# Softmax maxima split into fp16 parts behind their transpose, and group loads issued behind the division's transfers

### What does this kernel compute?

```python
h = _ada_norm(x, cond, ln1_g, ln1_b, ada1_w, ada1_b)
q, k, v = (_split_heads(h @ w + b) for w, b in ((wq, bq), (wk, bk), (wv, bv)))
q, k = _apply_rotary(q, sin, cos), _apply_rotary(k, sin, cos)
scores = jnp.einsum('bhqd,bhkd->bhqk', q, k) / np.sqrt(HD)
attn = jax.nn.softmax(jnp.where(mask, scores, -jnp.inf), axis=-1)
x = x + merge_heads(jnp.einsum('bhqk,bhkd->bhqd', attn, v)) @ wo + bo
h = _ada_norm(x, cond, ln2_g, ln2_b, ada2_w, ada2_b)
return x + jax.nn.gelu(h @ ff_w1 + ff_b1, approximate=False) @ ff_w2 + ff_b2
```

### What does the change do?

- Sync engine: in the first unit of a group, the loads of the next group's keys and values are issued behind the two transfers of sums and inverses instead of ahead of them; their own wait on out_copied goes.
- DVE: the row maxima (row_max, fp32) are transposed by TensorE before the split. The split into two fp16 parts is made out of PSUM straight into guard_row, [16, 128] elements for each part, and the copy out of PSUM goes. block_max has two halves, used in turn.
- The maxima run 16 blocks ahead of their unit's end instead of 12, and the transpose stands 4 uses behind the last of them instead of 2 (use 52 of a unit instead of 54).
- TensorE: the transpose has fp32 operands and a result of 16 x 128 instead of fp16 and 32 x 128.

```diff
-        AHEAD = 12
-        AHEAD_OF_GUARD = 2
+        AHEAD = 16
+        AHEAD_OF_GUARD = 4
...
-        block_max = sb("block_max", [P, NR, NQ])
+        block_max = sb("block_max", [P, 2, NR, NQ])
         row_max = sb("row_max", [P, NR])
-        guard = sb("guard", [P, 2, NR], F16)
-        guard_row = sb("guard_row", [2 * NR, 2, P], F16)
+        guard_row = sb("guard_row", [NR, 2, 2, P], F16)
...
                     for n in range(2):
                         sp.dma_start(qst[ROW_GUARD + n:ROW_GUARD + n + 1, par % NSLOT].rearrange("o h (t q) -> o (h t) q", q=P),
-                                     guard_row[n * NR:(n + 1) * NR, par % 2, :]).then_inc(guard_stored[par % 2], 16)
+                                     guard_row[:, par % 2, n, :]).then_inc(guard_stored[par % 2], 16)
...
                         sp.wait_ge(scores_ready, GH * KT * unit)
                         n = u + 2
                         load_queries((it * 2 + n // NQ) % NBG, n % NQ, n % NSLOT)
+                        sums_to_parts(unit - 1)
+                        inverses_to_rows(unit - 1)
                         if u % NQ == 0:
 
-                            sp.wait_ge(out_copied, 2 * unit - 1)
                             load_group((it * 2 + u // NQ + 1) % NBG, (u // NQ + 1) % 2)
                             load_values((it * 2 + u // NQ + 1) % NBG, (u // NQ + 1) % 2)
-                        sums_to_parts(unit - 1)
-                        inverses_to_rows(unit - 1)
                         store_guard(unit, u + 1)
                         store_out(unit - 1, u % 2, (it * 2 + (NQ * NBG + u - 1) // NQ) % NBG, (u - 1) % NQ)
                 sums_to_parts(NU)
...
-                def block_maximum(use, slot, j):
+                def block_maximum(use, slot, par, j):
                     dve.wait_ge(max_scores, START + use + 1)
-                    dve.reduce_max(block_max[:, j // NQ, j % NQ:j % NQ + 1], max_ps[:, slot, :], AX.X).then_inc(max_used, 1)
-
-                def guard_parts(unit, base):
+                    dve.reduce_max(block_max[:, par, j // NQ, j % NQ:j % NQ + 1], max_ps[:, slot, :], AX.X).then_inc(max_used, 1)
+
+                def row_maxima(unit, u, base):
 
                     dve.wait_ge(max_used, START + base + NMAX - AHEAD)
-                    steps = Steps(dve, dve_step, START + unit * MAX_STEPS)
-                    steps.then(dve.tensor_reduce(row_max[:, :], block_max[:, :, :], AX.X, ALU.max))
-                    steps.then(dve.tensor_scalar(guard[:, 0, :], row_max[:, :], -1.0 / GUARD_UNIT, None, ALU.mult))
-                    dve.scalar_tensor_tensor(out=guard[:, 1, :], in0=guard[:, 0, :], scalar=-GUARD_UNIT, in1=row_max[:, :],
-                                             op0=ALU.mult, op1=ALU.subtract).then_inc(guard_ready, 1)
+
+                    dve.wait_ge(max_scores, START + base - NUSE + GUARD_AT + 1)
+                    dve.tensor_reduce(row_max[:, :], block_max[:, (u + 1) % 2, :, :], AX.X, ALU.max).then_inc(row_max_ready, 1)
+
+                def guard_parts(unit, u, use, slot):
+
+                    dve.wait_ge(max_scores, START + use + 1)
+                    par = (u + 1) % 2
+                    dve.wait_ge(guard_stored[par], START + (unit - par) * 16)
+                    most = max_ps[0:NR, slot, 0:P]
+                    dve.tensor_scalar(guard_row[:, par, 0, :], most, -1.0 / GUARD_UNIT, None, ALU.mult).then_inc(dve_step, 1)
+                    dve.wait_ge(dve_step, START + unit + 1)
+                    dve.scalar_tensor_tensor(out=guard_row[:, par, 1, :], in0=guard_row[:, par, 0, :], scalar=-GUARD_UNIT,
+                                             in1=most, op0=ALU.mult, op1=ALU.subtract).then_inc(max_used, 1)
 
                 def beside(unit, u):
 
                     base = first_use(unit)
-                    for p, (_, j) in enumerate(USES):
+                    for p, (ahead, j) in enumerate(USES):
                         slot = (first_use(u) + p) % RING
                         if u >= 0 and p == RECIPROCAL_AT:
                             reciprocals(unit - 1)
                         if p == NMAX - AHEAD:
-                            guard_parts(unit, base)
+                            row_maxima(unit, u, base)
                         if j < NMAX:
-                            block_maximum(base + p, slot, j)
+                            block_maximum(base + p, slot, (u + ahead) % 2, j)
                         else:
-                            dve.wait_ge(max_scores, START + base + p + 1)
-
-                            par = (u + 1) % 2
-                            dve.wait_ge(guard_stored[par], START + (unit - par) * 16)
-                            dve.tensor_copy(guard_row[:, par, :], max_ps[0:2 * NR, slot, 0:P // 2].bitcast(F16))\
-                               .then_inc(max_used, 1)
+                            guard_parts(unit, u, base + p, slot)
...
                 def guard_rows(unit, slot, free):
-                    pe.wait_ge(guard_ready, START + unit + 1)
+                    pe.wait_ge(row_max_ready, START + unit + 1)
                     pe.wait_ge(max_used, START + free)
-                    pe.transpose(max_ps[0:2 * NR, slot, 0:P // 2].bitcast(F16),
-                                 guard[:, :, :].rearrange("p a r -> p (a r)"), keep["ident16"][:, :]).then_inc(max_scores, 1)
+                    pe.transpose(max_ps[0:NR, slot, 0:P], row_max[:, :], keep["ident"][:, :]).then_inc(max_scores, 1)
```

More of the change, by code:

```diff
@@ L857, in attention_stage @@
         dve_step = sem("dve_stepB", "vector")
-        guard_ready = sem("guard_ready", "vector")
+        row_max_ready = sem("row_max_ready", "vector")
         guard_stored = [sem(f"guard_stored{n}", "sync") for n in range(2)]
@@ L874, in attention_stage @@
         o_stored = [sem(f"o_stored{n}", "sync", 32) for n in range(2)]
-        MAX_STEPS = 2
         def first_use(unit):
@@ L1114, in _ @@
                 for j in range(AHEAD):
-                    block_maximum(j, (j - NUSE) % RING, j)
+                    block_maximum(j, (j - NUSE) % RING, 0, j)
                 beside(0, -1)
```

### What does the profiler show before the change?

One profiled execution on the slowest core, in us unless ns is written; L12 is line 12 of the kernel. 1 busy time (PEld: TensorE's weight loads), 2 busy tenths in 40 slices (PEclk: granted clock), 3 DMA queues, 4 the chain that ended last, 5 costly groups with the idle time before them and its releaser, 6 DMA issues. The chain is left out here.

```text
span 2984.6 us, 77120 instructions
## 1 busy us (share of the span) xinstructions
PE 2728.2 (91%) x27905; PEld 1206.5 (40%) x27905; DVE 2001.2 (67%) x3307; ACT 1672.3 (56%) x2643; POOL 1643.7 (55%) x843
## 2 busy tenths in 40 slices
PE   5777869999999999999999999999959999999999
PEld 4333323343444443434343333434324444444444
DVE  5889948887888887888878878878823322233221
ACT  2334413787887877777777877878722231133212
POOL 1657842777777777777777777777740112102210
PEclk9988977999999999999999999999979999999999
DMA  5433331002002002011020020020020111011100
GB/s 223 162 134 127 118 113 46 17 26 50 25 19 53 26 17 58 19 38 41 18 61 15 24 55 20 23 50 24 19 68 1 43 43 43 1 43 43 43 15 15
DMA packets 118694, 147.42 MB, mean 49 GB/s; under 512 B 20625, under 2 KB 85265, under 8 KB 117053
## 3 DMA queue, kind: packets, MB, share of 16 engines
q1 hardware_dynamic: 117758, 141.64, 15.6%
q10 hardware_dynamic: 580, 0.86, 0.1%
HBM read 99.43 MB, written 42.75 MB: 48 GB/s over the span
## 5 line engine op out<-in xcount | busy, mean ns | idle before, releaser
L1081 DVE TENSOR_REDUCE block_max<-max_ps 128x1 f32<-128x512 f32 x2124 | 1343.4, 684 | 277.4 <-PE max_ps L1134 274.2
L1056 ACT ACTIVATE probs<-st_ps,sc 128x512 f32<-128x512 f32 x2048 | 1273.6, 686 | 423.5 <-PE st_ps L1175 416.2
L993 POOL TENSOR_TENSOR psum<-probs 128x1024 f32<-128x1024 f32 x512 | 1206.1, 2377 | 461.3 <-PE l_ps L1201 461.3
L1134 PE MATMUL max_ps<-kst,qst 97*32 97x512 f16 x8496 | 873.8, 391 | 42.6 <-DVE block_max L1081 23.3
L1175 PE MATMUL st_ps<-qst,kst 99*32 99x512 f16 x8192 | 828.8, 382 | 7.4 <-issue 7.4
L1190 PE MATMUL o_ps<-probs,vst 128*32 128x512 f32 x4112 | 544.4, 592 | 0.9 <-issue 0.9
L1134 PEld LDWEIGHTS max_ps<-kst,qst 97*32 97x32 f16 x8496 | 249.7, 98 | 456.9 <-DVE block_max L1081 283.9
L1175 PEld LDWEIGHTS st_ps<-qst,kst 99*32 99x32 f16 x8192 | 240.6, 97 | 372.0 <-ACT probs L1056 136.7
L1370 PE MATMUL u_ps<-hC,w 128*128 128x512 f16 x1536 | 333.5, 379 | 1.3 <-POOL hC L1502 0.7
L1380 PE MATMUL y_ps<-w,gh 128*128 128x512 f16 x1536 | 334.0, 379 | 0.0
L1502 POOL TENSOR_TENSOR hC<-hfC,hC 128x512 f16<-128x512 f32 x32 | 36.0, 1156 | 477.9 <-ACT hC L1456 477.9
(11 more groups left out here) (118 smaller groups left out, 1779.6 us busy)
## 6 DMA issues: line engine op xcount, KB each, us to landing
raw<-in_L_cond_ff_w SPq DMA_DIRECT2D x16, 1024.0 KB, 5.8
kst<-k_hi SPq DMA_DIRECT2D x18, 512.0 KB
vst<-v SPq DMA_DIRECT2D x9, 1024.0 KB, 11.5
qst<-q_hi SPq DMA_DIRECT2D x68, 128.0 KB, 2.9
inv_sum<-inverses SPq DMA_DIRECT2D x132, 64.0 KB, 2.0
xs<-in_x SPq DMA_DIRECT2D x8, 1024.0 KB, 7.4
v<-vt SPq DMA_DIRECT2D x8, 1024.0 KB, 5.0
xsC<-in_x SPq DMA_DIRECT2D x8, 1024.0 KB, 8.0
```

The lines of the kernel that those rows point to most:

```text
L993: pool.tensor_tensor(psum2[:, j % 2, heads, :], probs[:, k % NSLOT, heads, :], probs[:, (k + 1) % NSLOT, heads, :], ALU.add).then_inc(sums ...
L1056: act.activation(probs[:, kt % NSLOT, hd, :], st_ps[:, n % RING, :], ACT.Exp, scale=keep["sc"][:, C_ALPHA:C_ALPHA + 1]).then_inc(probs_rea ...
L1081: dve.reduce_max(block_max[:, j // NQ, j % NQ:j % NQ + 1], max_ps[:, slot, :], AX.X).then_inc(max_used, 1)
L1134: mm = pe.matmul(max_ps[c:c + HD, use % RING, :], qst[0:rows, u % NSLOT, hd, qt * P + c:qt * P + c + HD], kst[0:rows, u // NQ % 2, hd, kc ...
```

### How long did it take before?

| | us |
|---|---|
| device time, median of 3 runs | 2995.76 (2990.32 to 3000.13) |
| the profiled execution's own time | 2986.57 |
| its span | 2984.6 |
| attention stretch, 490 to 2168 us | 1678.0 |
| TensorE / DVE / ScalarE / GpSimd busy in it | 1591.11 / 1386.68 / 1319.12 / 1273.87 |
| granted TensorE clock in it | 0.99 |

### What was predicted before the run?

TensorE, busy 1591.1 of 1678.0 us, bounds the attention stretch; only 86.9 idle us can be won. 55.5 + 20 - 6, about 70 us, plus some 3, takes 2995.8 to 2923 us; 8 in 10 between 2905 and 2955.

### What happened to the run time?

New time over old: 0.9683, so faster.

The changed kernel takes 2895.46 us, the median of 5 runs (2891.41 to 2899.08). The kernel before, now with 5 runs, takes 2990.32 us. The ratio is 0.9683, with a 95% interval of 0.9660 to 0.9705: about 95 us, or 3.2%, faster.

What follows compares the result with a forecast made beforehand.

Steps and rivals of the forecast that it cites:

- one coincidence of ends: DVE's first split step ended as a GpSimd addition did: 530.43 + 1.32 against 527.01 + 4.72.
- The step that failed: Attention stretch: TensorE, busy 1591.1 of 1678.0 us, sets the time, so only its 86.9 idle us can be won.
- the slots: TensorE's 23.0 us of waits for slots of max_ps, mostly put to eight group changes; about 20 us would go.
- The term of the split: TensorE's 55.5 us wait, 32 times, at the transpose of the maximum's parts goes, as the split moves behind it.
- an fp32 transpose: TensorE's transpose of the row maxima in fp32 may add 0.2 us, 32 times, about 6 us.
- DVE's saved work: DVE saves 2 us a unit, giving some 3 us more.
- The term for the group changes: With sums sent before key and value loads, about 20 of the 23.0 us of TensorE's slot waits go.
- The longer lead: Transpose four uses behind the maxima; with three ring slots DVE has passed them, so the 55.5 us wait goes.
- The two ways to a slower kernel: GpSimd still holds both steps, and late group loads delay the guard rows' store: near 3010 us; slower 0.03.

### Why was the prediction right in direction and too small in size?

**What made the kernel faster.** The main cause is that the split of the row maxima left the reach of GpSimd. Before, its two DVE steps took their inputs from SBUF, lasted 1.32 and 1.19 us for 16 elements a partition, and TensorE, which sets the time in this stage, stood still for about 1.7 us at the transpose in each of 32 units. Out of PSUM the steps take 0.27 us each, behind the transpose, and an ordinary unit went from 51.22 to 48.91 us with no TensorE idle time left. With the group loads put back ahead, so that the split and its lead alone were changed, the kernel took 2915.96 us against 2992.66. With the loads' order alone changed it took 2960.83 against 2992.66. So some 77 us stand for the split and 32 for the loads, where 95 were measured for both. In one trace of each kernel the shares add up: the 32 units gained 70.6 us by the split, 28.2 by the loads and 98.0 by both.

**That GpSimd held the steps** was read by the prediction from one coincidence of ends. In the trace before, both steps ended 0.03 us behind the end of a GpSimd instruction, the first behind an addition and the second behind the multiplication by the inverses; ahead of the loop, with GpSimd idle, each took 0.175 us. It is shown by two runs. With the old split untouched but GpSimd's additions cut into pieces of 0.42 us (6.68 us for 16), the steps fell to 0.39 and 0.38 us and the kernel took 2952.82 us against 2990.95. With the old split moved to the start of a pair of additions, by a longer lead alone, each step grew to the length of a whole addition, 2.27 and 2.26 us, and the kernel took 3097.07 us against 2992.66. The Trainium skill, "SBUF — State Buffer", section "Who interferes with whom", has the rule behind this: VectorE and GpSimd share a pair of SBUF ports, which the one that comes first keeps for its whole instruction, and a VectorE instruction wants it in a two-port mode or with two inputs in SBUF, not with one SBUF input outside those modes. The traces agree: 0.27 us out of PSUM, in the middle of an addition of 2.37 us, and up to 2.3 us out of SBUF, while the maxima with a single PSUM input stay at 684 and 685 ns in both kernels. The steps' shape changed along with their source, from 128 x 16 to 16 x 128 elements; no run has the one without the other.

**The step that failed.** The prediction said that only the 86.9 us in which TensorE was idle in the attention stretch could be won, and it added up idle time alone. Its idle terms were right in sum: 55.5 us at the transpose and 20 for the slots, 75.5 together, where the traces show 74.0 (86.9 us before, 12.9 after). But TensorE's busy time fell too, by 24.0 us (1594.7 to 1570.8 us), which the prediction put at nothing. Of these, 13.0 us are in the four mid-loop group changes, most of it time at a lower clock; 3.8 us are in two more units that had a clock of 0.97 before; 5.6 us are in the 22 other ordinary units (49.20 to 48.91 us in one of them), whose cause was not tested; and 1.6 us are in the first unit and at the loop's round.

**The term of the split** was TensorE's wait of 55.5 us, less 6 us for an fp32 transpose, plus 3 us for DVE's saved work: 52.5 us. An ordinary unit gained 2.3 us (51.22 less 48.91), which is some 74 us in 32. Beside the busy time, a second wait of 0.30 us stood behind every transpose (9.3 us in 31 waits with only the loads changed), which the prediction had booked to the group changes. The 0.2 us more for an fp32 transpose had no row behind it: the transpose takes 0.277 us against 0.224 us, 1.7 us in all and not 6.

**The term for the group changes** was 20 us, and 24.6 us came from the four mid-loop ones in the run with the loads alone: in the traces those units took 57.18, 57.22, 57.40 and 57.66 us before, and 51.22, 51.21, 51.21 us and, in the last, 51.20 us with the loads behind. The sum is near, but the reasoning behind it was not right. Idle time was counted and the clock was not. In each of these units TensorE stood idle for 2.9 to 3.2 us; in the one read in windows of 4 us, two windows at a granted clock of 0.50 and 0.73 followed. The busy time of that unit was 3.1 us higher (52.30 against 49.20): the clock cost as much as the wait. The Trainium skill, "TensorE: Matmul & The Clock Gate", section "What's actually happening", gives the engine two levels, 1.2 and 2.4 GHz; the stretch at 0.50 is the lower one. The prediction also spread this gain over all eight group changes. Those at the loop's round gave 2.2 us each on average, as an ordinary unit: 55.31, 55.36 and 56.54 us before, 54.67, 52.84 and 53.02 after. What they lose is at least in part the start of the loop's body, in which TensorE waits 2.2 to 2.9 us for nothing that the profile shows, in the kernel before, in the changed one and with the loads' order alone changed; what it is was not tested.

**The longer lead**, which the prediction counted as the reason why the wait at the transpose goes, does nothing in the changed kernel. With the short lead put back it took 2888.57 us, and an ordinary unit 48.91 us as with the long one. With the split behind the transpose, a single step of 0.22 us is left ahead of it, and TensorE does not wait for it in either kernel.

**The sum.** Predicted were 52.5 + 20 = 72.5 us and 2923 us; the range began at 2905. The 32 units gave 98.0 us in the traces, and the time is 2895.46 us. Some 5 us of the distance are the kernel before itself, 2995.76 us in the three runs at hand and 2990.32 us in five. The two ways to a slower kernel did not come: the steps out of PSUM are not held, and the late group loads (issued at 1111.87 to 1115.20 us) left no TensorE wait on kst, vst or the guard rows. One new wait is small: TensorE waits 0.95 to 1.0 us for ScalarE in three mid-loop group changes, 2.9 us in all.

### What carries over to other kernels?

A tiny VectorE instruction that takes over a microsecond while GpSimd works may be held; compare its end with the ends of GpSimd's instructions. The hold lasted, in all steps looked at but one, as long as what was left of the running GpSimd instruction, so moving the VectorE step in time can double it; reading it from PSUM took it away here, and cutting the GpSimd instruction in pieces did in all but one of 32 units. Price a stall of TensorE by what the whole unit gained or lost, idle and busy time together, since a falling clock and short waits behind the first one can come with it. And put small transfers that an engine's in-order queue waits for ahead of large loads that have time.

### What did the runs show that was not expected?

- A lead that was made longer by two uses in one place and four blocks in another, with nothing else changed, cost 104 us (3097.07 against 2992.66), because it took the two held steps from 2.5 to 4.5 us together. In the 32 units half of the loss is idle time of TensorE (50.0 us more) and half is busy time (53.6 us more), with the granted clock at 0.97 in an ordinary unit.
- An idle time of 2.9 us on TensorE was followed by a granted clock of 0.50, while of the 24 units with only the split's idle time of about 2.0 us 22 kept it at 1.00 and two showed 0.97 (52.85 and 52.87 us long in place of 51.2). The length of the idle time alone does not tell which: at the loop's round 2.3 to 2.6 us passed with the unit's clock at 1.00, and in the changed kernel with the loads ahead 2.56 us was followed by 0.57 for 4 us.
- The issue of an 8 KB store took 6.40 us on the sync engine when it stood behind 2.5 MB of loads (5.95 to 6.40 us at the four mid-loop changes), and 0.56 us ahead of them.
- In the kernel with short GpSimd instructions, one of 33 first steps of the split took 4.93 us and its unit 53.98 us in place of 49.57. It began at 1911.67 us, while a piece of GpSimd's ran, and ended at 1916.60 us, 0.03 us behind the last of the pieces that followed one another without a gap until 1916.57 us. So it was held through all of them; why it was not let in between two pieces, as in the other units, was not found.
